# Query-softmax attention: two folds on GpSimd and a sum of 14 columns, in place of three folds and a sum of 7

### What does this kernel compute?

```python
q = (queries @ Wq + bq).reshape(N, L, H, D)
k = (keys @ Wk + bk).reshape(N, S, H, D)
v = (values @ Wv + bv).reshape(N, S, H, D)
sm = jnp.einsum('nlhd,nshd->nlhs', q, k) / math.sqrt(D)
sm = jax.nn.softmax(sm, axis=1)
attn = jnp.einsum('nlhs,nshd->nlhd', sm, v).reshape(N, L, H * D)
return attn @ Wo + bo
```

### What does the change do?

GpSimd's third fold and its buffer and semaphore go. VectorE's sum per head reads the 14 columns of the second fold. GpSimd's wait for VectorE's sum of two tiles before (the buffer's reuse) moves from the third fold to the second.

```diff
-        f7 = [sb(f"f7{i}", [KT, H, 7]) for i in range(2)]
...
                         nc.gpsimd.tensor_tensor(f28[s % 2][:], pt[:, :, 0:28], pt[:, :, 28:56],
                                                 ALU.add).then_inc(half_done, 1)
                         reach(pool, half_done, k, 2 * NT, s + 1)
+                        reach(pool, z_done, k, 2 * NT, s - 1)
                         nc.gpsimd.tensor_tensor(f14[s % 2][:], f28[s % 2][:, :, 0:14], f28[s % 2][:, :, 14:28],
                                                 ALU.add).then_inc(quarter_done, 1)
-                        reach(pool, quarter_done, k, 2 * NT, s + 1)
-                        reach(pool, z_done, k, 2 * NT, s - 1)
-                        nc.gpsimd.tensor_tensor(f7[s % 2][:], f14[s % 2][:, :, 0:7], f14[s % 2][:, :, 7:14],
-                                                ALU.add).then_inc(tree_done, 1)
...
-                reach(dve, tree_done, k, 2 * NT, s + 1)
-                nc.vector.tensor_reduce(z[s % 2][:], f7[s % 2][:], AX.X, ALU.add).then_inc(z_done, 1)
+                reach(dve, quarter_done, k, 2 * NT, s + 1)
+                nc.vector.tensor_reduce(z[s % 2][:], f14[s % 2][:], AX.X, ALU.add).then_inc(z_done, 1)
```

More of the change, by code:

```diff
@@ L667, in query_softmax_attention @@
         f14 = [sb(f"f14{i}", [KT, H, 14]) for i in range(2)]
-        f7 = [sb(f"f7{i}", [KT, H, 7]) for i in range(2)]
         z = [sb(f"z{i}", [KT, H]) for i in range(2)]
         rz = [sb(f"rz{i}", [KT, H]) for i in range(2)]
-        (ident_done, s_ready, top_done, sub_ready, exp_done, half_done, quarter_done, tree_done,
+        (ident_done, s_ready, top_done, sub_ready, exp_done, half_done, quarter_done,
          z_done, rz_done, vz_done, o_ready, o_done, qx_done, own_done, picked,
@@ L674, in query_softmax_attention @@
              "ident_done", "s_ready", "top_done", "sub_ready", "exp_done", "half_done",
-             "quarter_done", "tree_done", "z_done", "rz_done", "vz_done", "o_ready", "o_done", "qx_done",
+             "quarter_done", "z_done", "rz_done", "vz_done", "o_ready", "o_done", "qx_done",
              "own_done", "picked", "attn_done"))
```

### What did one profiled run look like?

One profiled execution on the slowest core, in us unless ns is written; L12 is line 12 of the kernel. 1 busy time (PEld: TensorE's weight loads), 2 busy tenths in 40 slices (PEclk: granted clock), 3 DMA queues, 4 the chain that ended last, 5 costly groups with the idle time before them and its releaser, 6 DMA issues. The chain is left out here.

```text
span 4851.1 us, 113668 instructions
## 1 busy us (share of the span) xinstructions
PE 4390.0 (90%) x39668; PEld 3066.1 (63%) x39668; DVE 3687.7 (76%) x8170; ACT 2697.4 (56%) x5225; POOL 2121.5 (44%) x2014
## 2 busy tenths in 40 slices
PE   7777879999999879889999999998599999999799
PEld 4554436555555545458888888886277777777554
DVE  1115759999999868668888888884399999999677
ACT  1113434444444358556666666663288888888465
POOL 0001529999999824223333333330244444444143
PEclk8898979999999989899999999999799999999899
DMA  4551012222222200141221112113122222222100
GB/s 121 142 146 30 18 43 77 76 76 76 76 76 76 52 16 21 34 177 62 71 67 61 64 61 73 65 52 130 47 78 64 69 76 76 64 69 76 32 22 21
DMA packets 213639, 331.84 MB, mean 68 GB/s; under 512 B 27765, under 2 KB 144498, under 8 KB 213490
## 3 DMA queue, kind: packets, MB, share of 16 engines
q1 hardware_dynamic: 213490, 329.95, 23.5%
HBM read 197.60 MB, written 30.28 MB: 47 GB/s over the span
## 5 line engine op out<-in xcount | busy, mean ns | idle before, releaser
L1226 ACT ACTIVATE a_pThi<-psum 125x512 f16<-125x512 f32 x1344 | 755.8, 600 | 564.1 <-PE psum L1107 562.3
L1328 DVE TENSOR_REDUCE a_tops<-psum 128x1 f32<-128x500 f32 x1344 | 858.4, 676 | 158.2 <-PE psum L1094 101.2
L1277 DVE TENSOR_TENSOR a_pTlo<-psum,a_pThi 125x512 f16<-125x512 f32 x1344 | 845.3, 684 | 4.1 <-ACT a_pThi L1226 1.4
L1242 ACT ACTIVATE a_p<-psum,a_shift 128x1000 f32<-128x1000 f32 (+1 forms) x896 | 786.9, 889 | 90.4 <-DVE a_shift L1338 86.1
L1107 PE MATMUL psum<-ident,a_p 128*125 128x128 f32 x5376 | 778.9, 281 | 36.3 <-DVE a_pTlo L1277 34.9
L1107 PEld LDWEIGHTS psum<-ident,a_p 128*125 128x125 f32 x5376 | 683.0, 188 | 115.3 <-DVE a_pTlo L1277 48.5
L1125 PE MATMUL psum<-a_vhi,a_pThi 125*128 125x128 f16 (+1 forms) x5376 | 723.2, 198 | 0.9 <-DVE a_a L1306 0.4
L1125 PE MATMUL psum<-a_vhi,a_pTlo 125*128 125x128 f16 (+1 forms) x5376 | 719.3, 197 | 0.0
L1125 PE MATMUL psum<-a_vlo,a_pThi 125*128 125x128 f16 (+1 forms) x5376 | 719.0, 197 | 0.0
L781 ACT ACTIVATE a_p<-psum 125x896 f32<-125x896 f32 x384 | 352.3, 917 | 557.2 <-PE psum L713 557.2
L713 PE MATMUL psum<-a_qx,a_ks 128*125 128x224 f16 x3072 | 503.6, 265 | 79.5 <-DVE a_ntop L883 74.0
(11 more groups left out here) (267 smaller groups left out, 8999.1 us busy)
## 6 DMA issues: line engine op xcount, KB each, us to landing
a_ctxT<-in_ctxT SPq DMA_DIRECT2D x96, 750.0 KB, 4.3
a_ks<-a_khi SPq DMA_DIRECT2D x512, 93.8 KB, 2.1
a_ks<-a_klo SPq DMA_DIRECT2D x512, 93.8 KB, 2.1
sa_ctxT<-in_ctxT SPq DMA_DIRECT2D x32, 750.0 KB, 14.6
sa_cx<-in_ctx SPq DMA_DIRECT2D x32, 750.0 KB
a_cx<-in_ctx SPq DMA_DIRECT2D x32, 750.0 KB
qx_scratch<-a_stage SPq DMA_DIRECT2D x4, 3584.0 KB, 12.0
a_qx<-qx_scratch SPq DMA_DIRECT2D x32, 448.0 KB, 3.3
```

Source lines behind the costliest of these rows:

```text
L1226: nc.scalar.activation(pT[s % 2][0][:, 4 * i:4 * i + 4, :].rearrange("p t n -> p (t n)"), psum[0:KT, T_BANK + i, :], ACT.Copy).then_inc(hi ...
L1242: nc.scalar.activation(p[s % 2][:].rearrange("p (a n) -> p a n", a=3)[:, at:to, :], psum[:, at:to, 0:500], ACT.Exp, bias=shift[:, s:s + 1] ...
L1277: nc.vector.tensor_tensor(pT[s % 2][1][:, t, :], psum[0:KT, T_BANK + i, :].rearrange("p (t n) -> p t n", t=4), pT[s % 2][0][:, t, :], ALU. ...
L1328: nc.vector.tensor_reduce(tops[:, s, m:m + 1], psum[:, m, 0:500], AX.X, ALU.max).then_inc(tops_done, 1)
```

### How long did it take before?

| | before |
|---|---|
| median of 3 runs | 4860.01 us (4852.3 to 4861.82) |
| profiled execution | 4852.97 us, span 4851.1 us |
| TensorE (matmul) busy in the span | 4390.0 us (90%) |
| VectorE busy | 3687.7 us (76%) |
| ScalarE busy | 2697.4 us (56%) |
| GpSimd busy | 2121.5 us (44%) |
| first and last L832 begin | 730.1 and 1689.2 us |
| from 1300 to 1400 us: TensorE / VectorE / ScalarE / GpSimd busy | 92.03 / 91.69 / 43.85 / 93.42 us |

### Faster or slower?

New time over old: 1.0203, so slower.

| | before | after |
|---|---|---|
| median | 4860.01 us | 4953.77 us (4949.85 to 4965.97, 3 runs) |
| ratio to before | | 1.0203 (95% interval 1.017 to 1.0235) |
| profiled execution: span | 4851.1 us | 4964.1 us |
| first and last maximum of the stage begin | 725.4, 1683.5 us | 748.5, 1799.6 us |
| per tile: their distance / 383 | 2.502 us | 2.744 us |

The change made the kernel slower by about 94 us. The stage accounts for it: 0.242 us more per tile times 384 tiles is 93 us. What follows the stage is unchanged. The profiled execution of after also began the stage 23.1 us later, which is why its span grew by more than the medians differ. The changed code has not run by then. In the profiles of the four experiments, two of which are the changed kernel with one further edit, the stage began between 722.7 and 724.8 us. So this part is not put down to the change.

What follows compares the result with a forecast made beforehand. VectorE and GpSimd were both taken as full, coupled by holding. VectorE's 2.32 us tile plus 0.12 (sum) and 0.18 (holding) gave 2.62, +46 us; it took +0.08 per tile, +32 us: 4892 us, range 4845 to 4950.

Steps and rivals of the forecast that it cites:

- coupled by the holding of the scaling: Query-softmax tiles: VectorE's scaling waits until GpSimd's own operation is through, worth 0.18 us per tile; no wait for the fold.
- the growth of the sum: VectorE's sum at L859 reads 224 elements instead of 112 and grows by 0.12 us per tile.
- GpSimd would fall to about 2.0 us per tile: GpSimd's tile loses 0.44 us (L839), about 0.5 with its gap, and GpSimd begins to wait for exponentials.
- the size of the holding: VectorE's scaling (L864) held behind GpSimd: if it stays at 0.18 us, a tile takes 2.62 us, +46 us over 384 tiles.
- small waits of VectorE that might be absorbed: VectorE's small waits for other engines may be absorbed, against the long fold falling where L864 begins; 0.04 us per tile off.
- The way to the other side: GpSimd the real limit, holding all but vanishes, tiles at 2.44 us: -23 us, 4837 us; faster by over 0.2% had 0.2.

### Why was the prediction wrong?

The main cause of the measured outcome: without the third fold GpSimd is no longer full, so its 1.13 us first fold starts right behind each tile's exponentials, just ahead of VectorE's scaling of the values, and the scaling is held until that fold ends. The scaling's mean rose from 474 to 746 ns over the stage, 0.27 us in a tile of VectorE, the engine that sets the pace. The longer sum added 0.11 us to the tile directly. A wait that moved the fold behind the scaling, with all else as in the changed kernel, brought the scaling to 441 ns and the kernel from 4953.77 to 4871.3 us.

The tiles of all kernels side by side; the tile is the distance of the first and last maximum over 383, "held" is the mean of the scaling less its shortest, 291 ns.

| kernel | time us | tile us | sum ns | held us | tile less held us |
|---|---|---|---|---|---|
| before | 4860.01 and 4866.24 | 2.502 | 257 | 0.183 | 2.32 |
| changed | 4953.77 | 2.744 | 370 | 0.455 | 2.29 |
| longer sum alone, three folds kept | 4925.76 | 2.678 | 373 | 0.278 | 2.40 |
| fold removed alone, short sum | 4946.31 | 2.713 | 254 | 0.527 | 2.19 |
| folds cut to one head, long sum | 4833.31 | 2.421 | 375 | 0.012 | 2.41 |
| changed, fold waits for the scaling | 4871.3 | 2.532 | 374 | 0.150 | 2.38 |

What the scaling is held behind, counted over the 384 tiles of each timeline. A first fold counts as right behind its exponentials when it starts within 0.12 us of their end; a scaling counts as held when it takes over 0.32 us and ends 0.13 to 0.16 us behind the GpSimd instruction; the us are what these scalings take above 291 ns.

| kernel | first folds right behind their exponentials | scalings held behind a first fold | behind the spread of the queries |
|---|---|---|---|
| before | 36 | 13 (5.2 us) | 30 (36.6 us) |
| changed | 352 | 330 (165.0 us) | 0 |
| longer sum alone, three folds kept | 153 | 146 (78.7 us) | 30 (10.4 us) |
| fold removed alone, short sum | 353 | 348 (197.8 us) | 0 |
| folds cut to one head, long sum | 384 | 20 (1.1 us) | 0 |
| changed, fold waits for the scaling | 2 | 2 (0.7 us) | 30 (21.5 us) |

Before the change, half of the 70 us of holding was thus the spread, once per sample, only 5 us the long fold, and 26 us the two shorter folds. The change took the first away and added 160 us of the second. The size of the holding before could not tell the size of the one after, because other instructions made it.

Step by step:

- The prediction said that VectorE and GpSimd are both full, and that they are coupled by the holding of the scaling and not by a wait for the folds. That was right: with the folds nearly gone the tile fell to 2.421 us although the sum had grown.
- It put the growth of the sum at 0.12 us. Measured: 257 to 370 ns, 0.11 us. Right.
- It said GpSimd would fall to about 2.0 us per tile and begin to wait for exponentials. Right: 69.53 us of 100 busy, times 2.744, is 1.9 us, and it waited for them.
- The step that failed is the size of the holding. The prediction kept it at 0.18 us per tile, named the reason why it should grow (the long fold, started by the exponentials, falls where the scaling begins), gave that no number, and then took 0.04 us off instead, for +0.08 us per tile or 4892 us in all (0.08 times 384 is 31 us and not the 32 it gives, which changes nothing). Measured, the holding grew by 0.27 us to 0.455. The direction came out as forecast, but the median of 4953.77 us lies above the range's end of 4950.
- It took 0.04 us off for small waits of VectorE that might be absorbed. They were there, and larger. Between the first and the last maximum, VectorE's waits for TensorE's scores, and for ScalarE's part of the next sample's key items, fell from 17.0 and 23.5 us to 1.8 and 2.8: 0.09 us per tile, a third of what the holding added. The rows, before and then after, for the maximum and the key items:

```profile
L883 DVE TENSOR_REDUCE a_ntop<-psum 125x16 bf16<-125x896 f32 x382 | 413.3, 1082 | 17.3 <-PE psum L713 17.0
L606 DVE SCALAR_TENSOR_TENSOR a_klo<-psum,a_bk,a_khi 128x500 f16<-128x500 f32 x93 | 68.3, 735 | 24.6 <-ACT a_khi L599 23.5
...
L879 DVE TENSOR_REDUCE a_ntop<-psum 125x16 bf16<-125x896 f32 x383 | 412.2, 1076 | 1.8 <-PE psum L712 1.8
L606 DVE SCALAR_TENSOR_TENSOR a_klo<-psum,a_bk,a_khi 128x500 f16<-128x500 f32 x93 | 67.6, 726 | 2.8 <-ACT a_khi L599 2.8
```

- The way to the other side, that GpSimd was the limit, the holding would all but vanish and a tile take 2.44 us for 4837 us, was priced well: with the folds cut to one head it took 2.421 us and 4833.31 us. But its condition was wrong. Taking the third, shortest fold away doesn't end the holding, it raises it: with that alone changed the kernel took 4946.31 us.

The two parts of the change don't add up. The longer sum alone cost 59.5 us, the removed fold alone 80.1 us, and both together 94 us: what a change on one engine costs goes through where the other engine's fold then falls. The fold removed alone holds the scaling even longer (0.527 us) than the whole change (0.455). With the short sum the scaling starts sooner behind the fold's start, on the mean of those held 0.42 us against 0.49, so more of the fold is left to wait out. Both of these kernels also have GpSimd's wait for the sum moved to before the second fold. The move was not tried by itself; the changed kernel's profile lists 8.8 us of waiting there over the whole stage.

The terms of the tile nearly close. The sum (+0.11 us), the holding (+0.27), the waits (-0.09) and the attention's copy (405 to 192 ns once per sample, -0.02) make the changed tile 0.28 us longer, and it is 0.242. The rest, 0.03 us, was not placed; comparing each experiment with before in the same way leaves 0.00 to 0.03 us.

### What carries over to other kernels?

When a VectorE instruction reads two SBUF tensors while GpSimd is at work, compare its mean with its shortest duration: the difference is time lost to holding, and it shows as busy time, not as a wait. Taking some work off GpSimd doesn't shorten this loss by itself; here it shrank when the fold was moved, or when the folds were cut to almost nothing. The full GpSimd of the kernel before started 36 of 384 first folds right behind the exponentials, and the one with time to spare 352. If its longest instruction then starts just ahead of the VectorE instruction, the loss comes at nearly every tile. So ask before the change, from the timeline, what will release GpSimd's longest instruction and where the VectorE instruction stands at that moment, and give that a number. If needed, make GpSimd wait for the VectorE instruction: here such a wait won back 82 us.

### What did the runs show of the hardware?

- A wait added to an engine can make the kernel faster: 4953.77 to 4871.3 us, with the same instructions.
- A held scaling ends 0.13 to 0.16 us after the recorded end of the GpSimd instruction in front of it, in all six kernels and whichever that is: the 1.68 us spread of the queries, or a fold of 1.13, 0.60 or 0.43 us.
- The fp32 copy of the attention, 128x56 with one SBUF input, is held too: 192 ns in the changed kernel, 405 before, 903 with the longer sum alone, 726 with the wait added. The sums and maxima are not: the sum of 224 elements took 370 to 375 ns in every kernel that has it, and the maximum 1076 to 1084 ns in all six. The Trainium skill, in "SBUF — State Buffer", section "Who interferes with whom", separates them the same way: copies can enter a mode that takes the shared pair, reductions on this chip can't. The runs agree with both halves.
